# GpSimd's products for gated weights and masked keys: one instruction each in place of two or four

**Trace summary.** One profiled execution on the slowest core, in us unless ns is written; L12 is line 12 of the kernel. 1 busy time (PEld: TensorE's weight loads), 2 busy tenths in 40 slices (PEclk: granted clock), 3 DMA queues, 4 the chain that ended last, 5 costly groups with the idle time before them and its releaser, 6 DMA issues.

```text
span 129.6 us, 3179 instructions; the slowest of 8 cores (129.0 to 130.4 us)
## 1 busy us (share of the span) xinstructions
PE 120.3 (93%) x1151; PEld 77.3 (60%) x1151; DVE 81.4 (63%) x270; ACT 59.3 (46%) x124; POOL 45.0 (35%) x115
## 2 busy tenths in 40 slices
PE   6989999899999998899999999999899999999990
PEld 2356444474445767654766544556356678988980
DVE  0478877789666841479576789677777522345383
ACT  3024514152174475436454238524435845658340
POOL 3484631958600431531111989127003220000000
PEclk9999999999999999999999999999999999999999
DMA  4899649992000000000000000000000000000001
GB/s 87 160 300 310 121 120 341 266 374 118 3 0 5 0 0 3 0 5 0 0 5 0 3 0 5 0 0 0 5 0 5 0 0 0 5 0 0 0 0 43
DMA packets 2928, 7.39 MB, mean 57 GB/s; under 512 B 916, under 2 KB 1889, under 8 KB 2530
## 3 DMA queue, kind: packets, MB, share of 16 engines
q1 hardware_dynamic: 2626, 6.74, 18.0%
q10 hardware_dynamic: 288, 0.46, 1.6%
HBM read 7.07 MB, written 0.13 MB: 56 GB/s over the span
## 4 chain that ended last, share of the span: by engine, by line
PE 77%; DVE 11%; ACT 5%; issue 3%; POOL 2%; ACTq 0%; DVEq 0%; POOLq 0%
PE score L1235 17%; PE big L1042 7%; PE misc L1074 7%; PE score L1017 5%; ACT P L600 3%; PE misc L951 3%; PE misc L955 3%; PE big L1166 3%; PE big L1142 3%; PE misc L1185 3%; PE misc L1097 2%; PE big L1061 2%; PE score L955 2%; PE misc L990 2%; PE misc L965 2%
## 5 line engine op out<-in xcount | busy, mean ns | idle before, releaser
L1235 PE MATMUL score<-oneb 128*128 128x512 bf16 x107 | 32.8, 412 | 1.0 <-POOL oneb L516 1.0
L447 POOL TENSOR_TENSOR rs<-mv,mhalf 128x1 f32<-128x1 f32 (+1 forms) x18 | 9.9, 551 | 50.3 <-DVE mv L759 50.3
L810 DVE TENSOR_REDUCE mhl<-score 128x4 bf16<-128x308 f32 (+1 forms) x40 | 21.4, 556 | 6.9 <-PE score L1017 6.5
L600 ACT ACTIVATE P<-big 128x1024 f32<-128x1024 f32 (+1 forms) x16 | 15.8, 1019 | 17.2 <-PE big L1061 17.2
L1235 PEld LDWEIGHTS score<-oneb 128*128 128x128 bf16 x107 | 10.7, 106 | 10.1 <-issue 5.2
L559 ACT ACTIVATE hT<-misc,tab 128x128 f32<-128x128 f32 x16 | 7.2, 457 | 17.5 <-PE misc L965 12.8
L1074 PE MATMUL misc<-P,Vp 77*32 77x128 f32 (+1 forms) x320 | 12.4, 278 | 1.3 <-ACT P L600 1.1
L756 DVE BATCH_NORM_STATS2 bst<-misc 128x6 f32<-128x128 f32 x14 | 4.2, 297 | 13.7 <-PE misc L955 8.8
L1074 PEld LDWEIGHTS misc<-P,Vp 77*32 77x32 f32 (+1 forms) x320 | 7.7, 109 | 5.0 <-ACT P L600 3.7
L490 POOL TENSOR_TENSOR GW<-W,G 128x128 f32<-128x128 f32 x22 | 9.6, 458 | 0.2 <-DVE G L726 0.2
L772 DVE TENSOR_SCALAR xn<-xs,mv,rs 128x128 f32<-128x128 f32 x16 | 6.1, 378 | 3.3 <-POOL rs L447 3.3
(11 more groups left out here) (183 smaller groups left out, 236.6 us busy)
## 6 DMA issues: line engine op xcount, KB each, us to landing
WS<-in_ws SPq DMA_DIRECT2D x1, 1536.0 KB, 11.5
W<-in_w SPq DMA_DIRECT2D x1, 1472.0 KB, 22.0
W<-in_w SPq DMA_DIRECT2D x1, 1152.0 KB, 19.4
W<-in_w SPq DMA_DIRECT2D x1, 768.0 KB, 15.0
W<-in_w ACTq DMA_DIRECT2D x1, 320.0 KB, 6.7
W<-in_w SPq DMA_DIRECT2D x1, 320.0 KB, 7.5
gb<-in_gb SPq DMA_DIRECT2D x1, 320.0 KB, 13.0
xb<-in_xb SPq DMA_DIRECT2D x1, 320.0 KB, 16.8
```

The source lines that it names most:

```text
L447: g.tensor_tensor(rs[0:t, o, s:s + 1], mv[0:t, o, s, 1:2], mhalf[0:t], ALU.pow).then_inc(rstd[s], 1)
L600: nc.scalar.activation(P[s][0:kw, 8 * half:8 * half + 8, :].rearrange("p (g h) q -> p g (h q)", g=4), big[0:kw, :, 2 * half * T:2 * (half ...
L810: v.tensor_reduce(mhl[:, s, 32 * g:32 * g + 4], at(item)[:, 0:4 * kw].rearrange("p (h k) -> p h k", h=4), AX, ALU.max).then_inc(free(item), 1)
L1235: mm(score[:, turn % NB, :].rearrange("p (h k) -> p h k", h=8), oneb[:], oneb[:, 0:64].unsqueeze(1).broadcast_to([128, 8, 64]), start=True ...
```

**Old kernel.**

| | us |
|---|---|
| time, median (lowest, highest) | 131.59 (131.34, 132.46) |
| time of the profiled execution | 133.08 |
| its spans, eight cores | 129.0 to 130.4 |
| TensorE matmul busy | 120.3 (93%), 1151 instructions |
| VectorE busy | 81.4 (63%), 270 |
| ScalarE busy | 59.3 (46%), 124 |
| GpSimd busy | 45.0 (35%), 115 |
| chain that ended last | PE 77%, DVE 11%, ACT 5%, issue 3%, POOL 2% |
| of it: filler matmuls | 17% |

**Computes.**

```python
s = jnp.einsum('bqhd,bkhd->bhqk', q, k) * scale          # keys of each head apart
s = jnp.where(mask, s, jnp.finfo(s.dtype).min)
a = jax.nn.softmax(s, axis=-1)
x = x + g_msa * self_out                                 # self_out = attention @ attn_out_W
...
x = x + g_x * cross                                      # cross = attention @ co_W
...
mlp_out = h @ mlp_W2 + mlp_b2
x = x + g_mlp * mlp_out
```

**Modification.** Three of GpSimd's helpers issue one tensor_tensor with one more dimension in place of a Python loop of smaller ones. `kb`: one instruction of 128x4x128 in place of two of 128x2x128. `kx`: one of 128x4x77 in place of two of 128x2x77. `gw` of an MLP: one of 128x4x128, the gate broadcast over the four blocks, in place of four of 128x128; `gw` of an attention stays one of 128x128. The values written, the orders and the semaphore counts are the same.

```diff
-                k = qk[:, s, 1, :].unsqueeze(1).broadcast_to([128, 2, T])
-                for h in (0, 2):
-                    i = g.tensor_tensor(kbS[:, s, h:h + 2], k, cs("hm4", 4)[:, h:h + 2].unsqueeze(2).broadcast_to([128, 2, T]),
-                                        ALU.mult)
-                i.then_inc(kb_ready[s], 1)
+                k = qk[:, s, 1, :].unsqueeze(1).broadcast_to([128, 4, T])
+                g.tensor_tensor(kbS[:, s], k, cs("hm4", 4).unsqueeze(2).broadcast_to([128, 4, T]),
+                                ALU.mult).then_inc(kb_ready[s], 1)
...
-                k = kTX[:, c, s, :].unsqueeze(1).broadcast_to([128, 2, C])
-                for h in (0, 2):
-                    i = g.tensor_tensor(kbX[:, c, s, h:h + 2], k, cs("hm4", 4)[:, h:h + 2].unsqueeze(2).broadcast_to([128, 2, C]),
-                                        ALU.mult)
-                i.then_inc(kx_ready[s], 1)
+                k = kTX[:, c, s, :].unsqueeze(1).broadcast_to([128, 4, C])
+                g.tensor_tensor(kbX[:, c, s], k, cs("hm4", 4).unsqueeze(2).broadcast_to([128, 4, C]),
+                                ALU.mult).then_inc(kx_ready[s], 1)
...
-                for c in range(k):
-                    i = g.tensor_tensor(GW[:, s, GW_AT[name] + c, :], W[:, W_AT[name] + c, :], G[:, s, gate, :], ALU.mult)
-                i.then_inc(gw_done[s], 1)
+                g.tensor_tensor(GW[:, s, GW_AT[name]:GW_AT[name] + k, :], W[:, W_AT[name]:W_AT[name] + k, :],
+                                G[:, s, gate, :].unsqueeze(1).broadcast_to([128, k, 128]), ALU.mult).then_inc(gw_done[s], 1)
```

**Forecast.** TensorE, busy for 93% of the span, was taken to bound the kernel. The sum was 131.59 - 0.2 (first self keys) - 0.1 (head products) = 131.3 us, with a range of 130.3 to 132.5.

**Outcome.** The kernel now needs 1.5% more time.

| | before | after |
|---|---|---|
| time, median (lowest, highest), us | 132.03 (131.34, 132.53), 4 runs | 133.97 (133.84, 134.09), 4 runs |
| ratio, 95% interval | | 1.0151 (1.0112 to 1.0189) |
| profiled spans of the cores, us | 129.0 to 130.4 | 130.3 to 130.9 |

The change makes the kernel slower by 1.5%, which is 1.94 us; 131.3 us was predicted. The granted clock is 0.998 to 1.0 on all cores of the profiled execution after, and was 0.996 to 1.0 before, so the clock is not the cause.

A forecast was written before the change was run, and what follows sets the result against it.

The forecast's parts named there:

- GpSimd's saving: On GpSimd, 22 instructions removed at about 0.16 us each: about 3.5 us less of its 45.0 us busy time.
- At most 0.2 us: At the first self keys' product, TensorE's idle wait of 0.2 us shrinks; at most 0.2 us comes back.
- Another 0.1 us: VectorE's head products at 25.4 and 81.5 us meet GpSimd products ending 0.4 us earlier; may give back 0.1 us.
- The step that failed: Later GpSimd products (MLP weights, keys of later blocks) end well before TensorE reads them, so little lies on the path.
- The way to the other side: Long product holds VectorE; two or three head products or normalizations lose 0.5 to 0.8 us each: about 133.0 us, chance 0.15.

The follow-up runs named there:

- the repeat: The whole change, unaltered, timed once more beside the kernel before: 134.70 us, ratio 1.0165 (1.01 to 1.0229).

**Why the prediction was wrong.**

The prediction was 131.3 us, a little faster, with a range that ended at 132.5; measured was 133.97 against 132.03 us. "The traces lose" means here how much later the last result comes than before, counted on each core from the start of its first self keys' product; for the whole change that is 1.24 us.

- **GpSimd's saving was right, and worth next to nothing.** About 3.5 us less busy time was forecast from 0.16 us for each instruction taken away; it went from 45.0 to 41.3 us, and four blocks of MLP weights take 1.26 us where 1.2 was forecast and 1.70 was spent before. GpSimd waits for the variances of layer norms for 54 of its 90 us of idle time, and the time saved only lengthened its waits.
- **At most 0.2 us was to come back at the first self keys.** TensorE's wait of 0.2 us for them is gone, but VectorE pays for it: one long product there holds its sum `qk` (0.77 us, not 0.42), the next one the cast of its constants (1.28 us, not 0.63), and the first row maxima come later: 0.14 us was lost by 22 us, not won.
- **Another 0.1 us was to come back from the head products,** VectorE's scaling of an attention's output, at 25 and 81 us. They got shorter (0.47 and 0.61 us before, at most 0.24 after), and it was worth nothing. With the MLP weights alone short again the one at 25 us took 0.47 us again on most cores, and the traces were level with the kernel before by 33 us as in the whole change. With the keys alone short again both were short, and the loss stayed at 0.76 us across the one at 81 us. That one had met a sum of 0.46 us that the change does not touch. The 0.14 us of the start comes back where a head product stands that the prediction did not look at, near 29.5 us beside the cross keys: 0.38 us before, 0.24 after.
- **The step that failed is the one that left the long products off the path.** It asked when TensorE reads them, and they are indeed ready in time: after the change no matmul waits for GpSimd's keys or gated weights, and one weight load waits 0.3 us at the first self keys. The harm goes through VectorE. One long product of 1.26 us, started 0.25 us ahead of a layer norm's normalization, holds that instruction to its own end: 1.09 us where it took 0.34, with TensorE idle for 0.78 us ahead of the transpose. Near 73 us the self keys are done 0.15 us earlier than before, so the long cross keys start just as the next normalization does, and hold it for 0.81 us, with TensorE idle for 0.51 us. These two meetings are the main cause: they delay the end by 0.75 and 0.47 us, of 1.24 us in the traces and 1.94 us in the time.
- **The way to the other side was named, and given too small a chance.** The prediction said that a long product may hold VectorE to its end where short ones leave gaps, with about 133.0 us if two or three instructions lose 0.5 to 0.8 us each. Two did. It stood at 0.15, although the profile before had both meetings: a normalization starts at 34.04 us, 0.25 us behind four short products that run for 1.73 us, and takes 0.34 us because it gets in after the first of them. The profile before even had the price: a normalization at 6.26 us takes 0.94 us beside a GpSimd memset of 0.95 us. Only the head products' rows were read.

The runs that show it: with the MLP weights alone short again the kernel took 133.04 us (ratio 1.0065) and the traces lose 0.45 us; with the keys alone short again 133.78 us (1.0136) and 0.76 us, beside 132.3 us for the kernel before. The two add up to 1.21 of 1.24 us. The first of these times is clear of the whole change (1.0112 to 1.0189), the second is not; which step costs how much rests on the traces. With the MLP weights still one product of 1.26 us, only made ahead of the root and not behind it, the normalization took 0.34 us and the traces lose 0.47 us, so it is the meeting and not the length. With the weights in two halves the normalization took 0.55 us: it waits for the half that runs, not for both. With the long cross keys moved away from the second normalization as well, 0.23 us stays lost, which is the 0.22 us that a product of 128 columns still holds the normalization (0.56 us).

The Trainium skill, "SBUF — State Buffer", section "Who interferes with whom", says that VectorE and GpSimd share a pair of SBUF ports, that `copy`, `cast` and `tensor_scalar` on VectorE can enter modes that need it, and that who comes first holds it for the whole instruction while the other waits. The traces agree: the `tensor_scalar` normalizations and the cast of the constants, both from SBUF, end only behind the product beside them, by 0.08 and 0.28 us. On who comes first the profile's starts mislead: the second normalization is recorded 0.03 us ahead of the product that it waits for. The same section says that `tensor_reduce` on this chip never contends; here four row maxima from PSUM took 2.67 us beside the 1.26 us product at 79.3 us, and 2.66 us before, beside the four short ones.

When a normalization gets in, and when it has to sit out the next product, can be read from when VectorE comes free. In the kernel before, VectorE's instruction ahead of it ends ahead of the end of the running product (at 34.13 against 34.24 us, and at 72.46 against 72.60), and the normalization gets in at that end. In the change VectorE comes free at 73.27 us, just behind the self keys' end at 73.26; the cross keys already run, and the normalization waits for their end. With both moved it is the same, 72.61 against 72.60 us, and the wait is for a product of 128 columns. This is a reading of these cases; no run moved the phase in small steps.

What stays open: the traces account for 1.24 us, 0.9%, and the measured ratio was 1.0151 and then 1.0165, with 1.0112 and 1.01 as lower ends. The kernel with all long products moved away is 0.85% slower (0.42% at least) with 0.23 us lost in its traces. The spans of every execution counted, not of the profiled one alone, narrow it down. The middle one of the eight cores takes 129.4 us before, 130.5 and in the repeat 130.7 after, 130.2 with the keys alone short, 129.9 with the weights alone short and 129.7 with both meetings moved, so a typical core loses about what the traces say. What is left over lies in how far the slowest core trails that one (0.7 to 0.9 us before, 0.6 to 1.3 in the other kernels) and in the time outside the spans (2.1 us before, 2.0 to 3.0 in the others). Why these are longer, no run here tells.

**What to carry to other kernels.**

Before you merge short GpSimd instructions into a long one, list the VectorE instructions that start while it will run, and look at those whose operands all lie in SBUF: each can be held until the long one ends, on the path if it is a layer norm's step. Here merging did no harm where VectorE worked from PSUM at the time; whether it pays where GpSimd is itself the limit was not tried. A merge also moves what comes behind it, so look at the next meetings too. If a product must be long, put it into the time in which GpSimd waits anyway, ahead of the small instruction that releases VectorE, not behind it.

**What the runs showed of the hardware that I had not expected.**

- The wait is to the end of the instruction that runs, not of the row of instructions: with one product of 512 columns the normalization took 1.09 us, with two of 256 columns 0.55, with four of 128 columns 0.34.
- The recorded start does not say who waits: the second normalization is recorded at 73.19 us, 0.07 us ahead of the end of one product and 0.03 us ahead of the start of the next, and was held to the end of the next. VectorE's instruction ahead of it ran until 73.27 us.
- A GpSimd memset holds a normalization too: 0.94 us beside one of 0.95 us.
- It holds for more than normalizations: the cast of the constants took 1.28 us against 0.63, the second sum `qk` 0.77 us against 0.42, the query product `qm` from SBUF 0.96 against 0.68.
- A faster engine moves the meetings: the second loss came from a product that started 0.15 us earlier beside the normalization, and that was 0.70 us long where it had been 0.44.
